# Attention over the keys past 112: one copy of the turned probabilities, two banks, no zero blocks

## The edit

rest_T holds the turned probabilities once, image 0 on partitions 0 to 63 and image 1 on partitions 64 to 127, with no zero blocks. Its products run over 64 partitions. Image 0 is summed in bank B[7], image 1 in B[5], and chunk 2 is read in two halves by the residual.

```diff
-        rest_T = sb("rest_T", [128, 3, 128])
+        rest_T = sb("rest_T", [128, 128 + REST])
...
-        REST_AT = (0, 2, 1)
+        ATT = [B[7], B[5]]
...
-                for m, to in ((0, 128 + REST), (1, 0)):
-                    last = pe.matmul(B[3][m * REST:(m + 1) * REST, to:to + REST], prob[:, 2, SIDE:TOK],
+                for m in range(2):
+                    last = pe.matmul(B[3][m * REST:(m + 1) * REST, 128 + REST:128 + 2 * REST], prob[:, 2, SIDE:TOK],
                                      ident_s[:, m * REST:(m + 1) * REST], start=True, stop=True)
...
+                halves = [slice(m * REST, (m + 1) * REST) for m in range(2)]
                 for m in range(2):
-                    to = B[7][:, m * XD:(m + 1) * XD]
-                    pe.matmul(to, side_T[:, m, :], emb[0:SIDE, m, :], start=True, stop=False)
-                    pe.matmul(to, rest_T[:, REST_AT[m], :], emb[:, 2, :], start=False, stop=True)
-                for m in range(2):
-                    pe.matmul(B[7][m * REST:(m + 1) * REST, 2 * XD:3 * XD], side_T[:, 2, m * REST:(m + 1) * REST],
-                              emb[0:SIDE, m, :], start=True, stop=False)
-                pe.matmul(B[7][:, 2 * XD:3 * XD], rest_T[:, REST_AT[2], :], emb[:, 2, :], start=False,
-                          stop=True).then_inc(s_o, 1)
+                    pe.matmul(ATT[m][:, 0:XD], side_T[:, m, :], emb[0:SIDE, m, :], start=True, stop=False)
+                for m, rows in enumerate(halves):
+                    pe.matmul(ATT[m][:, 0:XD], rest_T[rows, 0:128], emb[rows, 2, :], start=False, stop=True)
+                for m, rows in enumerate(halves):
+                    pe.matmul(ATT[m][rows, XD:2 * XD], side_T[:, 2, rows], emb[0:SIDE, m, :],
+                              start=True, stop=False)
+                for m, rows in enumerate(halves):
+                    last = pe.matmul(ATT[m][rows, XD:2 * XD], rest_T[rows, 128:128 + REST], emb[rows, 2, :],
+                                     start=False, stop=True)
+                last.then_inc(s_o, 1)
...
-            dve.memset(rest_T[:], 0.0)
...
-                flat = rest_T[:].rearrange("p c q -> p (c q)")
-                dve.tensor_copy(flat[0:REST, 0:192], B[3][0:REST, REST:REST + 192])
-                dve.tensor_copy(flat[REST:128, 192:384], B[3][REST:128, 0:192]).then_inc(s_pd, 1)
+                dve.tensor_copy(rest_T[:], B[3][:, REST:REST + 128 + REST]).then_inc(s_pd, 1)
...
-                for c in range(3):
-                    last = dve.scalar_tensor_tensor(out=h1[:, par, c, :], in0=B[7][:, c * XD:(c + 1) * XD],
-                                                    scalar=rinv[:, c:c + 1], in1=h0[:, par, c, :],
+                for c, m, rows, at in ((0, 0, slice(0, 128), 0), (1, 1, slice(0, 128), 0),
+                                       (2, 0, slice(0, REST), XD), (2, 1, slice(REST, 2 * REST), XD)):
+                    last = dve.scalar_tensor_tensor(out=h1[rows, par, c, :], in0=ATT[m][rows, at:at + XD],
+                                                    scalar=rinv[rows, c:c + 1], in1=h0[rows, par, c, :],
                                                     op0=ALU.mult, op1=ALU.add)
```

## What the kernel has to compute

```python
h = tok(x, W, b, cls_token, pos_emb)            # (128, 144, 128)
h = jnp.concatenate([h, txt], axis=1)           # (128, 176, 128)
# attention on layernorm(h)
embs = relu(x @ We1 + be1) @ We2 + be2
kq = relu(x @ Wk1 + bk1) @ Wk2 + bk2
K, Q = kq[..., :64], kq[..., 64:]
A = softmax(einsum('bqd,bkd->bqk', Q, K))
h = h + einsum('bqk,bkd->bqd', A, embs)
h = h + ffn(layernorm(h))                       # 8 experts, each takes its 1024 best tokens
```

## Where the time went without the edit

| | |
|---|---|
| Time, median of 3 runs | 1218.54 us (1217.16 to 1220.97) |
| Profiled execution, its own time | 1219.38 us |
| Its span in the profile | 1217.6 us |
| TensorE busy | 978.3 us (80%) |
| VectorE busy | 830.2 us (68%) |
| ScalarE busy | 592.0 us (49%) |
| GpSimd busy | 640.7 us (53%) |
| Chain that ended last | PE 35%, DVE 27%, issue 14%, POOL 13%, ACT 5% |

### Its profile

How to read it: one execution, slowest core, us unless ns; L and a number is a source line. 1 busy time by engine, 2 the same in 40 slices (tenths; PEclk the granted TensorE clock), 3 DMA queues, 4 the chain that set the end, 5 groups by cost and what they waited for, 6 DMA issues and landing times.

```text
span 1217.6 us, 24511 instructions
## 1 busy us (share of the span) xinstructions
PE 978.3 (80%) x6899; PEld 864.6 (71%) x6899; DVE 830.2 (68%) x2510; ACT 592.0 (49%) x1307; POOL 640.7 (53%) x644
## 2 busy tenths in 40 slices
PE   3899999999999999999999999999823338977760
PEld 2888888888888888888888888888612337866660
DVE  2578778778778877877877877887568883442310
ACT  2556555555555555655655555565324204543320
POOL 2555545555555555555555555554100017888875
PEclk9899999999999999999999999999855556988895
DMA  8232232233333223223223223332120001223232
GB/s 339 68 114 90 90 113 87 91 105 95 91 94 105 90 91 112 89 90 114 87 91 107 93 91 97 102 93 50 52 42 0 0 11 51 42 41 41 39 31 26
DMA packets 99249, 99.11 MB, mean 81 GB/s; under 512 B 34322, under 2 KB 89106, under 8 KB 98962
## 3 DMA queue, kind: packets, MB, share of 16 engines
q1 hardware_dynamic: 87954, 90.33, 23.7%
q0 software_dynamic: 11264, 8.40, 5.0%
HBM read 70.69 MB, written 27.98 MB: 81 GB/s over the span
## 4 chain that ended last, share of the span: by engine, by line
PE 35%; DVE 27%; issue 14%; POOL 13%; ACT 5%; DMA 2%; SPq 1%; DVEq 1%; ACTq 0%; POOLq 0%
POOL out L1380 8%; DVE xm L1002 7%; PE bank L553 7%; PE bank L372 6%; POOL xs L1370 5%; DVE h L1037 4%; PE bank L563 4%; DVE reach L1110 4%; PE bank L518 4%; DVE st L986 4%; PE bank L374 3%; PE bank L373 3%; DVE parts L954 3%; PE bank L570 2%; ACT side_T L827 2%
## 5 line engine op out<-in xcount | busy, mean ns | idle before, releaser
L1318 POOL TENSOR_TENSOR parts<-xs,parts 128x858 fp32r<-128x858 f32 x128 | 261.7, 2044 | 255.7 <-ACT parts L783 251.6
L800 ACT ACTIVATE shared<-bank,bup_s 128x352 f32<-128x352 f32 x256 | 134.3, 550 | 105.8 <-PE bank L374 105.8
L372 PE MATMUL bank<-parts 128*128 128x286 f32 (+1 forms) x448 | 150.0, 335 | 22.4 <-POOL parts L1318 22.4
L1002 DVE TENSOR_SCALAR xm<-h,mv,rs 128x128 f32<-128x128 f32 x192 | 156.2, 872 | 1.3 <-POOL rs L1330 1.3
L374 PE MATMUL bank<-parts 128*128 128x286 f32 (+1 forms) x448 | 141.5, 316 | 0.0
L373 PE MATMUL bank<-parts 128*128 128x286 f32 (+1 forms) x448 | 141.4, 316 | 0.0
L1370 POOL DMA_INDIRECT xs<-xm_dram,row x64 | 64.3, 1005 | 130.5 <-DVE row L1251 111.3
L783 ACT CAST parts<-xs 128x858 fp32r<-128x858 f32 x128 | 115.4, 902 | 12.7 <-DMA xs<-in_x 12.7
L821 ACT ACTIVATE shared<-bank,nmax 128x176 f32<-128x176 f32 x192 | 75.8, 403 | 89.2 <-DVE nmax L978 89.2
L1380 POOL DMA_INDIRECT out<-lg_y,row x64 | 103.6, 1618 | 25.9 <-issue 18.6
L1330 POOL TENSOR_TENSOR rs<-rs,half_s 128x3 f32<-128x3 f32 x128 | 110.7, 865 | 10.0
(11 more groups left out here) (196 smaller groups left out, 2401.2 us busy)
## 6 DMA issues: line engine op xcount, KB each, us to landing
xs<-in_x SPq DMA_DIRECT2D x64, 858.0 KB, 4.5
w_s<-in_w SPq DMA_DIRECT2D x2, 2048.0 KB
out<-h SPq DMA_DIRECT2D x64, 56.0 KB
xm_dram<-xm SPq DMA_DIRECT2D x64, 56.0 KB
out<-h SPq DMA_DIRECT2D x64, 55.5 KB
xm_dram<-xm SPq DMA_DIRECT2D x64, 55.5 KB
shared<-in_txt SPq DMA_DIRECT2D x64, 32.0 KB, 3.5
out<-h SPq DMA_DIRECT2D x64, 32.0 KB
```

Source lines behind the costliest of these rows:

```text
L372: pe.matmul(to, w_lo, x_hi, start=start, stop=False)
L800: act.activation(hid[:, m, 0:2 * TOK], UP[m][:, 0:2 * TOK], ACT.Relu, bias=bup_s[:, m:m + 1]).then_inc(s_ra, 1)
L1002: last = dve.tensor_scalar(outs[:, c, :], rows[:, c, 0:D], mv[:, c, 0:1], rs[:, 1, c:c + 1], ALU.subtract, ALU.mult)
L1318: pool.tensor_tensor(xs_lo[:, part, :], xs[:, par, part, :], xs_hi[:, part, :].bitcast(f32), ALU.subtract).then_inc(s_xl, 1)
```

## Forecast, written ahead of the run

Per pair, VectorE's path through xm and the residual was taken to bound the loop, not TensorE's attention. 1218.5 + 18.6 us for the residual's fourth operation, less nothing for the copy, gave 1237 us, range 1229 to 1242.

## On the chip

Slower: a run takes 2.3% more time than it did.

| | before | after |
|---|---|---|
| Time, median | 1218.91 us (1217.16 to 1220.97, 4 runs) | 1246.62 us (1245.41 to 1247.41, 4 runs) |
| Ratio, 95% interval | | 1.0229 (1.0217 to 1.0241) |
| Profiled execution, own time / span | 1219.38 / 1217.6 us | 1245.41 / 1243.6 us |
| Mean period of a pair, residual to residual, pairs 3 to 60 | 13.18 us | 13.67 us |

What follows compares the result with a forecast made beforehand.

Steps and rivals of the forecast that it cites:

- The copy of rest_T that is saved is worth nothing: VectorE, pair loop: the saved 0.36 us copy ends in a wait for ScalarE's xnT_hi and moves nothing behind it; counted as nothing.
- The other outcome that the prediction allowed for: VectorE, pair loop: the copy's 0.36 us counts, pair 0.07 us shorter, 4.5 us in all, 1214 us; chance of faster 0.07.
- Faster attention on TensorE is not needed: TensorE, pair loop: last attention product ends by 618.31, residual starts only at 619.39; earlier attention only lengthens TensorE's idling.
- The 0.2 us that the products over 64 partitions were to save on TensorE: TensorE, attention: products over half the partitions gain perhaps 0.2 us per pair, a gain that isn't needed.
- The residual, with four operations for three, is on the path: VectorE, residual: chunk 2 read from two banks makes three operations (0.88 us) four, which lands on the path; 18.6 us over 64 pairs.
- An operation over 64 partitions has the same 136 elements per partition, so I price it like the others, 0.88 / 3 = 0.29 us: VectorE, residual: the added operation costs 0.29 us per pair, as the others do; 64 x 0.29 = 18.6 us.

## Review

### Why the prediction was wrong in size and right in direction

The main cause: the residual (on VectorE, attention times a factor plus h0) is split for the 128 rows of chunk 2 in an operation on partitions 0 to 63 and one on 64 to 127, on the path that sets every pair's period. With that split alone put into the kernel before, the period rose from 13.18 to 13.67 us, as in the change, and the time from 1218.54 (the kernel before, run beside it) to 1250.95 us. With both halves of chunk 2 in one bank and the residual in three operations again, all else as in the change, the time was 1221.19 us. Between pairs 3 and 60 the traces of the kernels before and after take 751.28 and 779.05 us, 27.8 us more; the whole change cost 27.7 us. That the two agree so well is partly luck: the few pairs outside pay for the split too, and the change is 1.7 us shorter than the kernel before in all that lies outside.

The steps of the prediction, one by one:

- **The copy of rest_T that is saved is worth nothing, since VectorE's next operation on the path waits for ScalarE: right.** After the single copy and the short reciprocal behind it, VectorE waited 0.56 us for ScalarE's xnT_hi, where it had been idle for 0.07 us. The other outcome that the prediction allowed for, that the copy counts and a pair gets 0.07 us shorter, did not come.
- **Faster attention on TensorE is not needed: right.** TensorE's wait for VectorE's split of the hidden layer grew from 28.4 to 64.6 us in total between 100 and 850 us. With the residual whole again and the rest of the change kept, the kernel was no faster than before (1221.19 against 1218.54 us). The 0.2 us that the products over 64 partitions were to save on TensorE did not come: attention took 1.82 us for 1.73.
- **The residual, with four operations for three, is on the path: right.** From one wait of TensorE to the next residual's start the path is as long as before to 0.01 us, and the period grew by what was added behind that start.
- **"An operation over 64 partitions has the same 136 elements per partition, so I price it like the others, 0.88 / 3 = 0.29 us": this step failed.** The operation costs the period 0.49 us. A fourth operation that starts at partition 0 like the others, put into the kernel before, cost 0.27 us per pair and gave 1236.35 us in all, near the 1237 us that was forecast. The other 0.22 us comes from where the new operation starts. Operations that start at the same partition overlap by 0.08 us; the one that starts at partition 64 waited until the one ahead had ended (0.10 us more with its slightly longer duration, 0.37 us for 0.35), and so did the h0 sum, VectorE's next read of PSUM, at partition 0 again, 1.5 us later and not touched by the change (0.12 us). With the two halves in the other order in the kernel with the split alone, the h0 sum was on time and the residual 0.10 us longer.
- **The range**, 1229 to 1242 us, was set around one price for the operation, and so the measured 1246.62 us lies outside it.

The change takes 4.3 us less than the split alone, with the same period between pairs 3 and 60. What does that stays open: swapping the order of the two halves alone also took 3.3 us off the split alone, most of it outside these pairs.

The kernel before showed this price. It copied rest_T in two operations, on partitions 0 to 63 and 64 to 127, with the reciprocal behind them at partition 0 again:

```profile
615.46 0.35 DVE L1025 COPY rest_T<-bank 64x192 f32<-64x192 f32 x1 [0.82 <-PE bank L585]
615.82 0.36 DVE L1026 COPY rest_T<-bank 64x192 f32<-64x192 f32 x1
616.21 0.18 DVE L1027 RECIPROCAL rinv<-rsum 128x3 f32<-128x3 f32 x1
```

That is 0.36 and 0.39 us from start to start behind operations of 0.35 and 0.36 us, no overlap, while the residual's three operations of 0.35 us in the same pair took 0.88, not 1.05. In the change, behind the one copy over 128 partitions, the reciprocal starts after 0.27 us.

The Trainium skill, page VectorE: DVE Perf Modes, section Two Vector instructions with no wait between them, has a model for this: an operation is held until all earlier ones have finished when an input starts in another quarter of the partitions than in the last operation that read that memory, or its output in another than the last output into that memory. The traces agree in each of these places: the upper half of the residual, the operation behind it in the run with the halves swapped, the reciprocal behind the second copy, and the h0 sum, whose last PSUM read ahead was the residual's. In the same page's section The DRAIN you can't avoid it stands that an operation that isn't held starts earlier; here that was 0.08 us before the end of the one ahead.

Open: with chunk 2 in one bank about every second pair was 0.12 us longer, most of it in the mean/variance group, which took 0.40 us for 0.31. No run separates what does it.

### What to carry to other kernels

Splitting a VectorE operation by partitions can cost more than one operation: here, where the start moved from partition 0 to 64, it lost the overlap with its neighbour, and the next operation that went back to 0 lost it again, even with six other operations in between. On the path that sets the time, keep the pieces whole and let the engine with slack do the joining; here TensorE can write both halves of chunk 2 into one bank, and with that the kernel took 1221.19 us for 1246.62. To price an added operation, take the distance from start to start of neighbours of the same kind, with the same change of partitions between them.

### What the runs showed of the hardware that was not expected

- VectorE, 136 elements per partition, PSUM and SBUF to SBUF: 0.27 us from start to start at the same starting partition, 0.36 us when the start moves from 0 to 64. A sum from PSUM over 408 elements started 0.23 us behind the start of the mean/variance group, 0.35 us when the last PSUM read before it had started at partition 64.
- TensorE: attention with four of its eight products over 64 partitions, on two banks, took 1.82 us; with three products over zero-padded blocks of 128 partitions in their place, seven in all, it took 1.73 us. The products over halves started in pairs, 0.007 us apart, but such a pair came about every 0.21 us, and the full-height ones came every 0.12 us. With both halves of chunk 2 in one bank the pairs started as close together, into partitions 0 to 63 and 64 to 127 of that bank.
- VectorE's xm: the last of its three operations took 2.06 us where the other two took 0.34 us each, before and after. It ran beside GpSimd's subtraction (617.31 to 619.39), started 0.10 us behind it and ended 0.08 us after it. That the subtraction is what stretches it is read from these times; no run took it away:

```profile
617.41 2.06 DVE L1002 TENSOR_SCALAR xm<-h,mv,rs 128x128 f32<-128x128 f32 x1
```
